# A two-step graph layer with top-p attention and a routed FFN: masking ramp, halvings, pool order, norm root and first loads rearranged

## What was changed

1. `steep`, `nv`, `v_ok` and `m_ok` go: in step 2 VectorE makes the ramp itself, as in step 1.
2. A round of `search` makes one halving pass over the row instead of three (HALVINGS still holds for the probes).
3. GpSimd's round ends in the order scatter, second scale, first scale, shift, instead of shift, first scale, second scale, scatter.
4. The two norms in a row take one root, of v(1+eps)+eps^2, instead of two in sequence.
5. In step 2 VectorE adds up the rows (`sums`) behind `keep` instead of ahead of it, and scales the attended tile (`rows_a`) at the end of the round instead of right behind `keep`.
6. The first weight loads of the expert stage alternate with the first row loads.

```diff
                 def rsqrt(dst, x, y, a):
-                    pool.memset(rq[:, 7:8], -0.5)
-                    link(pool.tensor_scalar(x, x, EPS, None, ALU.add))
+                    link(pool.memset(rq[:, 7:8], -0.5))
                     link(pool.tensor_tensor(y, x, rq[:, 7:8], ALU.pow))
...
                 def second_scale(i):
...
-                    link(pool.tensor_copy(rq[:, 0:1], mvB[:, p, 1:2]))
-                    link(rsqrt(rq[:, 3:4], rq[:, 0:1], rq[:, 1:2], rq[:, 2:3]))
-                    link(pool.tensor_tensor(rq[:, 4:5], rq[:, 3:4], rq[:, 3:4], ALU.mult))
-                    link(pool.tensor_tensor(rq[:, 4:5], rq[:, 4:5], mvB[:, p, 1:2], ALU.mult))
-                    link(rsqrt(rq[:, 5:6], rq[:, 4:5], rq[:, 1:2], rq[:, 2:3]))
-                    pool.tensor_tensor(rB[:, p:p + 1], rq[:, 5:6], rq[:, 3:4], ALU.mult).then_inc(r2_ok, 1)
+                    link(pool.tensor_scalar(rq[:, 0:1], mvB[:, p, 1:2], 1.0 + EPS, EPS * EPS, ALU.mult, ALU.add))
+                    rsqrt(rB[:, p:p + 1], rq[:, 0:1], rq[:, 1:2], rq[:, 2:3]).then_inc(r2_ok, 1)
...
-                    if there(k - 1):
-                        shifted(k - 1)
-                        first_scale(k - 1)
+                    if there(k - 5):
+                        scatter(k - 5)
                     if there(k - 2):
                         second_scale(k - 2)
-                    if there(k - 5):
-                        scatter(k - 5)
+                    if there(k - 1):
+                        first_scale(k - 1)
+                        shifted(k - 1)
...
-                def steep(i):
-
-                    act.wait_ge(v_ok, i + 1)
-                    act.activation(M[:, 0:N], e_of(1, i)[:, 0:N], ACT.Identity, bias=nv[:, i % 2:i % 2 + 1],
-                                   scale=STEEP).then_inc(m_ok, 1)
...
-                    if there(k + 1):
-                        steep(k + 1)
...
                 def search(s, i):
...
-                        for _ in range(HALVINGS):
-                            link(dve.tensor_scalar(c(6), hi[:, 0:1].bitcast(I32), 0.5, None, ALU.mult))
-                            link(dve.scalar_tensor_tensor(t[:, 0:1].bitcast(I32), lo[:, 0:1].bitcast(I32), 0.5,
-                                                          c(6), ALU.mult, ALU.add))
-                            link(dve.scalar_tensor_tensor(M[:, :], e, t[:, 0:1], e,
-                                                          ALU.is_ge, ALU.mult, accum_out=t[:, 1:2]))
-                            bracket(p, TT)
+                        link(dve.tensor_scalar(c(6), hi[:, 0:1].bitcast(I32), 0.5, None, ALU.mult))
+                        link(dve.scalar_tensor_tensor(t[:, 0:1].bitcast(I32), lo[:, 0:1].bitcast(I32), 0.5,
+                                                      c(6), ALU.mult, ALU.add))
+                        link(dve.scalar_tensor_tensor(M[:, :], e, t[:, 0:1], e,
+                                                      ALU.is_ge, ALU.mult, accum_out=t[:, 1:2]))
+                        bracket(p, TT)
...
                 def keep(s, i):
...
-                    if s == 0:
-                        link(dve.tensor_scalar(M[:, 0:N], e, lev[:, i % 2, 0:1], STEEP, ALU.subtract, ALU.mult))
-                    else:
-                        dve.wait_ge(m_ok, i + 1)
+                    link(dve.tensor_scalar(M[:, 0:N], e, lev[:, i % 2, 0:1], STEEP, ALU.subtract, ALU.mult))
                     dve.scalar_tensor_tensor(e, M[:, 0:N], lev[:, i % 2, 1:2], e, ALU.add, ALU.min).then_inc(a_ok, 1)
...
                             if there(k + 1):
                                 select(1, k + 1)
-                            if there(k - 1):
-                                sums(1, k - 1)
                             if there(k + 1):
                                 search(1, k + 1)
                                 keep(1, k + 1)
-                        if there(k):
-                            rows_a(s, k)
-                        if s == 1:
+                            if there(k - 1):
+                                sums(1, k - 1)
                             if there(k - 5):
                                 slots(k - 5)
...
                             if there(k - 1):
                                 moments(k - 1)
+                        if there(k):
+                            rows_a(s, k)
...
-                for b in range(WBUF):
-                    weights(b)
                 for b in range(NBLK):
+                    if b < WBUF:
+                        weights(b)
                     r0 = sp.value_load(row_i[0:1, b:b + 1], min_val=0, max_val=E8 * PITCH + (SPARE - 1) * P)
```

More of the change, by code:

```diff
@@ L247, in build @@
         sinv = sb("sinv", [P, 2])
-        nv = sb("nv", [P, 2])
         rinv = sb("rinv", [P, 1])
@@ L321, in build @@
         (adj_used, qw_ok, lg_ps, lg_ev, cl_ok, ce_ok, e_ok, a_ok, t_ps, t_ev, at_used, xr_ok, xa_ok, xt_ps, xt_ok,
-         z_ps, k_ok, h_ok, h_out, ch, pch, probe_ok, first, second, third, last_ok, b_ok, g_ok, v_ok, m_ok, probe_ok2) = (
+         z_ps, k_ok, h_ok, h_out, ch, pch, probe_ok, first, second, third, last_ok, b_ok, g_ok, probe_ok2) = (
             sem(f"{name}_g") for name in (
@@ L325, in build @@
                 "xa_ok", "xt_ps", "xt_ok", "z_ps", "k_ok", "h_ok", "h_out", "ch", "pch", "probe_ok", "first", "second", "third", "last_ok",
-                "b_ok", "g_ok", "v_ok", "m_ok", "probe_ok2"))
+                "b_ok", "g_ok", "probe_ok2"))
         passes = (first, second, third)
@@ L555, in first_scale @@
                     pool.wait_ge(s1_ok, i + 1)
-                    link(pool.tensor_copy(rq[:, 0:1], mvA[:, p, 1:2]))
+                    link(pool.tensor_scalar(rq[:, 0:1], mvA[:, p, 1:2], EPS, None, ALU.add))
                     rsqrt(rA[:, p:p + 1], rq[:, 0:1], rq[:, 1:2], rq[:, 2:3]).then_inc(r1_ok, 1)
@@ L1031, in select @@
                         window(p, W, TT, Fh)
-                        dve.tensor_scalar(nv[:, p:p + 1], v, -STEEP, None, ALU.mult).then_inc(v_ok, 1)
                         link(dve.tensor_tensor(c(8), Fh, TT, ALU.is_ge))
@@ L1087, in search @@
                         level(s, i)
-                        if s == 1:
-                            link(dve.tensor_scalar(M[:, 0:N], e[:, 0:N], lev[:, p, 0:1], STEEP, ALU.subtract, ALU.mult))
                     fresh()
```

## What the kernel has to compute

```python
for n in range(2):
    probs = softmax(Xa @ W1.T @ W2.T @ (Xa @ W3.T).T)
    keep the largest of each row while the mass before them is under 0.9
    A = kept / kept.sum(-1)
    Xf, Xa = R @ Xf, A @ Xa
    Z = Z + Xf @ U1[n].T + Xa @ U2[n].T
x = x + layernorm(X + Z) * ln_g + ln_b
xn = layernorm(layernorm(x)) * gamma + beta         # eps 1e-5 in both
x = x + sum over the two best experts of w_e * (gelu(xn @ W1[e] + b1[e]) @ W2[e] + b2[e])
```

## Baseline

| | |
|---|---|
| median of 3 runs | 2453.14 us (2449.53 to 2454.08) |
| profiled execution, its own time | 2453.95 us |
| its span | 2452.2 us |
| busy over the span | PE 83%, PEld 66%, DVE 64%, ACT 51%, POOL 37% |
| 60 to 1080 us (step 1) | PE busy 929 of 1020 us, clock 0.96 |
| 1500 to 1750 us (step 2) | PE 218.3, DVE 197.1, ACT 206.0, POOL 196.1 of 250 us, clock 1.00 |
| 1750 to 2000 us (step 2, with one search) | PE 175.4 of 250 us, clock 0.87 |
| 2140 to 2452 us (experts) | PE 240.5 of 312 us, clock 0.87 |
| PE waits in the round from 1613.7 to 1653.6 us | 1.02, 1.28, 1.30, 0.59, 0.91 us, each for ScalarE |
| PE in its transposes, 1250 to 2050 us | one wait of 55 us for the masked tile of VectorE |

### One profiled run, no edit

The page is one execution under the profiler, slowest core; times in us unless marked ns, Lnnn a source line. Parts: engine busy times, 40 slices in busy tenths (PEclk is TensorE's granted clock), DMA queues, the critical chain, the costliest instruction groups (busy, mean ns, idle before and its releaser), DMA issues. The chain is left out here.

```text
span 2452.2 us, 35038 instructions
## 1 busy us (share of the span) xinstructions
PE 2030.8 (83%) x10274; PEld 1612.2 (66%) x10274; DVE 1568.8 (64%) x5458; ACT 1260.6 (51%) x1807; POOL 914.0 (37%) x2935
## 2 busy tenths in 40 slices
PE   5799994999999999679998888888888715328997
PEld 4677773777777778457676666767676514318997
DVE  4655658665655552177778787878787788743443
ACT  4333331333333331798888888887888722003432
POOL 0000000000000000355777777777777735142443
PEclk9899996999999999889999999999999758658999
DMA  4334432434444422211211111111211000217986
GB/s 126 86 83 91 100 84 50 96 85 86 100 85 99 100 76 77 70 59 45 70 51 58 60 58 60 60 59 61 74 44 48 16 7 16 97 37 188 218 209 148
DMA packets 121916, 198.61 MB, mean 81 GB/s; under 512 B 8704, under 2 KB 98624, under 8 KB 121408
## 3 DMA queue, kind: packets, MB, share of 16 engines
q1 hardware_dynamic: 110672, 181.20, 27.0%
q0 software_dynamic: 10992, 14.66, 3.8%
HBM read 144.67 MB, written 51.16 MB: 80 GB/s over the span
## 5 line engine op out<-in xcount | busy, mean ns | idle before, releaser
L801 ACT ACTIVATE AT<-bank 128x512 f32<-128x512 f32 (+1 forms) x364 | 197.5, 571 | 322.6 <-PE bank L646 322.0
L658 PE MATMUL bank<-Xa,AT 128*128 128x256 f32 x1352 | 328.6, 386 | 28.6 <-ACT AT L801 28.6
L690 PE MATMUL bank<-far 128*128 128x257 f32 x1352 | 349.5, 391 | 0.0
L690 PE MATMUL bank<-X,far 128*128 128x257 f32 x1352 | 349.0, 387 | 0.0
L792 ACT COPY L<-bank 128x512 f32<-128x512 f32 (+1 forms) x416 | 191.0, 516 | 302.3 <-PE bank L742 299.8
L658 PE MATMUL bank<-X,AT 128*128 128x256 f32 x1352 | 324.7, 381 | 0.0
L454 POOL MEMSET st<- 128x1 f32 x52 | 5.1, 98 | 855.7 <-ACT E L823 852.1
L690 PEld LDWEIGHTS bank<-far 128*128 128x128 f32 x1352 | 249.5, 192 | 93.2 <-issue 59.6
L690 PEld LDWEIGHTS bank<-X,far 128*128 128x128 f32 x1352 | 246.3, 189 | 90.2 <-issue 56.9
L658 PEld LDWEIGHTS bank<-Xa,AT 128*128 128x128 f32 x1352 | 249.5, 193 | 64.6 <-ACT AT L801 35.8
L646 PE MATMUL bank<-ident,E 128*128 128x128 f32 x1040 | 161.0, 283 | 143.8 <-DVE E L1119 112.4
(11 more groups left out here) (362 smaller groups left out, 4027.5 us busy)
## 6 DMA issues: line engine op xcount, KB each, us to landing
far<-in_adjT SPq DMA_DIRECT2D x104, 832.0 KB, 4.7
M<-in_W1e SPq DMA_DIRECT2D x59, 512.0 KB, 4.3
xg<-stat SPq DMA_DIRECT2D x24, 1170.0 KB, 12.4
E<-xg SPq DMA_DIRECT2D x59, 130.0 KB, 2.7
far<-in_W2e SPq DMA_DIRECT2D x1, 4096.0 KB, 13.1
far<-in_x SPq DMA_DIRECT2D x1, 3328.0 KB, 12.5
h_dram<-hb SPq DMA_DIRECT2D x26, 128.0 KB, 4.7
X<-in_x SPq DMA_DIRECT2D x26, 128.0 KB, 3.1
```

What stands on the lines that cost most here:

```text
L658: last = pe.matmul(psA[:, 0:D], AT[:, n % NAT, y, :], (Xa1[:, jt, :] if s else X0[:, jt, 0:D]), start=(jt == 0), stop=(jt == T - 1))
L690: last = pe.matmul(psR[n % 2][:, 0:D + 1], adj[:, j // HALF, j % HALF, :], (X0 if n < T else Xf1)[:, j, :], start=(j == 0), stop=(j == T - 1))
L801: act.activation(AT[:, n % NAT, 0:w, :], psT[n % 2][:, 0:w * P].rearrange("p (y n) -> p y n", y=w), ACT.Relu).then_inc(t_ev, 1)
```

## Measured

Slower: a run takes 1.3% more time than it did.

The changed kernel takes 2483.14 us (2482.72 to 2483.49, 4 runs) beside 2451.34 us for the kernel before on the same chip: a ratio of 1.0129, 95% interval 1.0112 to 1.0147. It is slower by 32 us, where 2364 us was forecast, some 89 us less than the 2453 us from which the forecast started.

The account below looks back on a forecast made before the run. It took the round as bound by TensorE plus handing over between ScalarE and GpSimd, not VectorE. 2453 - 62 (rounds) - 29 (halvings) - 3 (loads) = 2359 us, 2391 us with one repeated search; it took 2364 us, range 2335 to 2398 us.

Parts of the forecast that it names:

- the rivals: Follow-up runs' other explanations: GpSimd's order, later row sums and scaling, VectorE's added 1.95 us, or `aim`'s own length; no chances given.
- VectorE idled 7.14 us a round, so 1.95 us more fits.: Step 2: VectorE's added 1.95 us falls inside its 7.14 us idle; needing 34.7 us a round, it stays under TensorE.
- The round falls by 2.8 us, 62 us in all.: Step 2: a round drops from 39.84 to about 37.0 us, over some 22 full rounds.
- The 37.0 us: Step 2: forecast round length, with 1.3 us of wait and 1.5 us from the logit copies gone.
- ScalarE's 3.08 us stood in TensorE's way.: Step 2: ScalarE's ramp amid the logit copies, where TensorE waited 0.59 and 0.91 us; removing it gains 1.5 us a round.
- A shorter root on GpSimd lets the first threshold start sooner, 1.3 us of wait gone.: Step 2: some 4.5 us a round less on GpSimd starts the first threshold about 2 us sooner, removing 1.3 us of wait.
- Two halvings fewer save 9.7 us a search, 29 us.: Three searches: a halving takes 4.85 us while TensorE stands still; two fewer save 9.7 us each, if one round suffices.
- the 32 us for a repeated one: Searches: where one round doesn't suffice, a further round costs about 32 us; each search got four chances in five.
- The first loads give perhaps 3 us.: Expert stage: alternating the first weight and row loads saves perhaps 3 us.
- It ends slower only if ... a busier VectorE stretches each round while searches repeat.: Slower case: later attended-tile scaling or busier VectorE stretches rounds while two or three searches repeat: 2480 us, chance 0.02.

## Afterwards

### Why the prediction was wrong

**The main cause: VectorE's passes over 3327 columns hold up GpSimd, and the change moved them onto a stretch of GpSimd that ScalarE and TensorE wait for.** With ScalarE making the ramp, VectorE waited 7.1 us a round for it, and its mask pass began after GpSimd had put out the second probe threshold. With VectorE making the ramp, the ramp (1.95 us) and the mask pass that applies it (3.68 us) start right behind the choice of the cut, during `aim`, the part of GpSimd's program that stands between a tile's first and second threshold. Two one-column instructions there grow from 0.22 us each to 1.78 and 3.49 us, 4.8 us together. From the first threshold to the second GpSimd takes 15.7 us instead of 10.2 us, ScalarE waits 4.9 us, TensorE 5.6 us, and its clock then drops to 0.53 for some microseconds. The round grows from 39.4 to 42.7 us. Four further kernels, each timed and traced, show it (means over the same 20 rounds):

| kernel | time | round |
|---|---|---|
| before | 2452.0 us | 39.4 us |
| before, ramp on VectorE, nothing else | 2534.6 us | 43.2 us |
| changed | 2483.1 us | 42.7 us |
| changed, ramp back on ScalarE | 2410.1 us | 39.5 us |
| changed, ramp and mask pass 7 us later on VectorE | 2386.8 us | 38.2 us |
| changed, second threshold made ahead of `aim` | 2465.2 us | 41.9 us |

The second and the fourth row show that the ramp's move is enough for the loss and that without it the loss is gone. The fifth row rules out the rivals: there VectorE makes the ramp, so its added 1.95 us don't limit the round, GpSimd's program is that of the change, the row sums and norms stand behind the search as the change put them, only sooner by the 5.6 us of the two passes, and the kernel is 96 us faster than the changed one.

The Trainium skill has the mechanism, in "SBUF — State Buffer", section "Who interferes with whom": VectorE and GpSimd share one port pair, held for the whole instruction by a VectorE instruction in a two-port mode or, against a GpSimd instruction that reads SBUF, by one with two SBUF inputs; one with at most one input, outside those modes, doesn't contend. The traces agree: the ramp (1.95 us, 0.59 ns a column, where the mask pass takes 1.11) and the mask pass (two inputs, 3.68 us) each held one GpSimd instruction to their own end. They agree with the last part too: in the run with the second threshold ahead of `aim`, VectorE's one-input maximum over 3327 columns (3.62 us from 1637.21 us) ran beside some ten GpSimd instructions of usual length.

Point by point:

- *VectorE idled 7.14 us a round, so 1.95 us more fits.* True for VectorE, and this is the step that failed: the added pass got no price because it fell into VectorE's idle time, and I did not ask what its earlier start would collide with. It cost ScalarE a wait of 4.9 us a round, TensorE one of 5.6 us, and the kernel 73 us. The trace before had the evidence: a one-column operation on GpSimd averaged 1.12 us in one line and 0.26 to 0.31 us in its neighbours. I took the 1.12 us for the cost of the operation; it was the mean of 42 of 0.27 us and of 15 that sat under a pass (3.5 us).
- *The round falls by 2.8 us, 62 us in all.* It rose by 3.3 us, 66 us over 20 rounds. The 37.0 us themselves were within reach: with the ramp and the mask pass 7 us later, eight rounds in a row in which no pass held up a threshold took 36.8 us, where the kernel before took 40.0 us for the same eight, and TensorE's waits for ScalarE fell there from 5.1 to 2.9 us a round. Over all 20 rounds that kernel has 38.2 us, since in three of the first ones the passes still held up the second threshold for ScalarE.
- *ScalarE's 3.08 us stood in TensorE's way.* Part of it: the kernel with the ramp 7 us later on VectorE is 23 us faster than the one with the ramp back on ScalarE (2386.8 and 2410.1 us), though its row sums and norms come sooner too. The ramp also filled time in which the threshold was being made: ScalarE found it ready after the ramp.
- *A shorter root on GpSimd lets the first threshold start sooner, 1.3 us of wait gone.* Borne out, and yet no gain by itself: in the changed kernel ScalarE's wait ahead of the first probe fell from 3.65 to 1.51 us, and TensorE's wait of 1.3 us went (25.9 us over 20 rounds before, 1.6 us after). But with the ramp on ScalarE again, where both held as well, the round stayed at 39.5 us: there TensorE waits 1.1 us for the attended tile, which VectorE scales behind the norms; I had called that harmless.
- *Two halvings fewer save 9.7 us a search, 29 us.* Right. Three searches ran, one round each. With the ramp back on ScalarE, so that little but the halvings differs in them, TensorE's waits in them fell from 36.2, 54.7 and 55.1 us to 26.6, 44.6 and 43.3 us, 31.5 us in all. In the changed kernel they were 26.6, 39.5 and 43.1 us. That one round would be enough each time was a guess that held. No search repeated, so no run shows the 32 us for a repeated one. With one chance in five for each of the three, that price puts the forecast's mean at 2378 us; the 2364 us that were taken lie below it.
- *The first loads give perhaps 3 us.* Right in size: from the first weight load of the expert stage to the end, the two kernels with the old order took 247.2 and 244.9 us, the four with the new one 241.6 to 242.4 us. No run had this alone.
- *It ends slower only if ... a busier VectorE stretches each round while searches repeat.* The rounds were stretched, but not because VectorE had too much to do: GpSimd was held up under its passes. And the kernel was slower without a repeated search, which this case had asked for.

Of the 66 us that the 20 rounds lost, TensorE's idle time has 38 us and its busy time 28 us (687 us before, 715 us after, for the same tiles), at a granted clock of 0.99 before and 0.91 after. What the clock alone costs wasn't separated by a run. Open too is what the three changed orders and the shorter root are worth one by one.

### What to carry to other kernels

Before moving work to an idle engine, ask which instructions of its neighbours will run beside it. Here a long pass on VectorE, with two inputs or at half the usual time a column, held up the GpSimd instructions that met it, so such a pass belongs beside GpSimd work that nobody waits for: 7 us later in the same round turned a loss of 1.3% into a gain of 2.7%. When a tiny instruction has a mean several times that of its neighbours, look at its single durations; a mean of 1.12 us was 0.27 us for three in four and 3.5 us for the rest.

### What the hardware showed that I had not expected

One-column GpSimd instructions that take 0.2 to 0.6 us alone took up to 3.9 us under a 3.7 us pass of VectorE, while that pass was hardly slowed (3683 to 3751 ns over all mask passes of the kernel before). VectorE's maximum over 3327 columns (3.6 us) and its short MAX8 passes held nothing up. In the changed kernel a wait of TensorE of 5.6 us was followed by a granted clock of 0.53 over the next 6.3 us, and the clock was 0.91 on average from 1500 to 1750 us; in the kernel before, with no wait over 1.4 us in the rounds read, it was 1.00 there.
